# Two graph layers: layer 1's projections as three split products, four-head stacks, and one stage order per engine

## What was changed

- Layer 1's x, Wq, Wk and Wv are each cut into a high and a low F32R part, and every product of q1, k1 and v1 becomes three: high x high, low weight or low x against the other's high. ScalarE copies the high part of x, VectorE takes the difference (new stage x1 on VectorE). The weights are cut once, for the first graph, out of a staging area in A1.
- v1's four steps are now two token blocks times two pairs of relations, 512 columns each, where they were four relations of two blocks.
- Layer 1's stacks Qs1 and Ks1 hold four heads in place of eight. The second half of the heads goes where the first was, after unit 3's maxima (first1_used), and the next graph's first half after unit 7's (second1_used). The columns of Wq and Wk and the entries of bq and bk are permuted on their way in, so that four heads are one chunk.
- The input x is loaded into xb itself, and zf0 shares oT0's memory.
- Each engine has an order of stages of its own.

```diff
-ORDER_TEXT = """
-S0.7/1 Z1/3 load_xT/0 v1.0/2 T0.6/1 T0.7/1 load_adj/0 W1/3 load_xTf/1 m1/2 S1.0/2 r1/3 A0.1/1 v1.1/2 o0/1 h1/2
-O0/1 v1.2/2 S1.1/2 v1.3/2 v0/0 N0/1 X1/3 T1.0/2 S1.2/2 S1.3/2 b1/2 L0.0/1 T1.1/2 L0.1/1 F0/1 F1.0/3 T1.2/2 k0/0
-Y0/1 F1.1/3 S1.4/2 T1.3/2 m0/0 q0/0 F1.2/3 S1.5/2 S1.6/2 T1.4/2 A1.0.0/2 A1.0.1/2 A1.0.2/2 A1.0.3/2 F1.3/3
-S1.7/2 R0.0/0 T1.5/2 S0.0/0 R0.1/0 F2.0/3 T1.6/2 F2.1/3 T0.0/0 S0.1/0 R0.2/0 h0/0 S0.2/0 F2.2/3 T1.7/2 R0.3/0
-T0.1/0 F2.3/3 load_adjT/1 T0.2/0 x1/1 A1.1.0/2 S0.3/0 R0.4/0 S0.4/0 r2/3 q1/1 R0.5/0 k1/1 T0.3/0 A1.1.1/2
-load_x/0 A1.1.2/2 S0.5/0 R0.6/0 T0.4/0 V1/2 A0.0/0 S0.6/0 Y1/3 e0/0 A1.1.3/2 R0.7/0 T0.5/0
-"""
+ORDER_TEXTS = {
+    "PE": """
+T0.4/1 A0.0/1 v1.1/2 R0.7/1 T0.5/1 S1.0/2 v1.2/2 T0.6/1 S1.1/2 v1.3/2 S1.2/2 T0.7/1 X1/3 S1.3/2 T1.0/2
+A0.1/1 F1.0/3 o0/1 T1.1/2 v0/0 F1.1/3 T1.2/2 N0/1 F1.2/3 S1.4/2 S1.5/2 T1.3/2 L0.0/1 S1.6/2 L0.1/1 k0/0
+T1.4/2 A1.0.0/2 A1.0.1/2 A1.0.2/2 A1.0.3/2 q0/0 F1.3/3 T1.5/2 S1.7/2 F2.0/3 T1.6/2 F2.1/3 R0.0/0 F2.2/3
+T1.7/2 R0.1/0 F2.3/3 T0.0/0 x1/1 A1.1.0/2 A1.1.1/2 R0.2/0 A1.1.2/2 q1/1 T0.1/0 R0.3/0 A1.1.3/2 k1/1 T0.2/0
+R0.4/0 Z1/2 v1.0/1 R0.5/0 T0.3/0 W1/2 R0.6/0
+""",
+    "DVE": """
+S0.3/1 R0.4/1 W1/3 S0.4/1 k1/2 R0.5/1 v1.0/2 S0.5/1 R0.6/1 r1/3 S0.6/1 R0.7/1 S1.0/2 v1.1/2 S0.7/1 S1.1/2
+X1/3 v1.2/2 v1.3/2 S1.2/2 S1.3/2 T1.0/2 O0/1 T1.1/2 N0/1 T1.2/2 S1.4/2 T1.3/2 S1.5/2 S1.6/2 F0/1 k0/0 Y0/1
+T1.4/2 q0/0 m0/0 T1.5/2 S1.7/2 T1.6/2 R0.0/0 V1/2 S0.0/0 T1.7/2 R0.1/0 m1/1 S0.1/0 x1/1 R0.2/0 r2/3 S0.2/0
+R0.3/0 q1/1 Y1/3
+""",
+    "ACT": """
+X1/3 o0/1 S1.2/2 F1.0/3 F1.1/3 S1.3/2 N0/1 S1.4/2 S1.5/2 S1.6/2 k0/0 F1.2/3 q0/0 F1.3/3 S1.7/2 S0.0/0 x1/1
+S0.1/0 T0.0/0 v0/0 q1/1 T0.1/0 S0.2/0 V1/2 k1/1 T0.2/0 S0.3/0 S0.4/0 T0.3/0 S0.5/0 T0.4/0 T0.5/0 S0.6/0
+S1.0/1 T0.6/0 S0.7/0 S1.1/1 T0.7/0
+""",
+    "POOL": """
+r1/2 O0/0 b1/1 e0/0 F0/0 Y0/0 X1/2 r2/2 Y1/2
+""",
+    "SP": """
+load_xT/0 load_adj/0 h1/2 k0/0 q0/0 h0/0 q1/1 k1/1 load_xTf/0 load_adjT/0 load_x/0 Y1/3
+""",
+}
...
-        wq1, wk1, wo1 = (sb(f"w{a}1_sb", [P, C, D]) for a in "qko")
-        wv1 = sb("wv1_sb", [P, R, C, D])
+        wo1 = sb("wo1_sb", [P, C, D])
+        wq1h, wq1l, wk1h, wk1l = (sb(f"w{a}1{b}_sb", [P, C, D], F32R) for a in "qk" for b in "hl")
+        wv1h, wv1l = (sb(f"wv1{b}_sb", [P, C, R, D], F32R) for b in "hl")
...
-        xT1 = sb("xT1", [P, C, N])
+        xh1, xl1 = (sb(a, [P, C, N], F32R) for a in ("xh1", "xl1"))
...
-        Qs1, Ks1 = (sb(a, [ST, Q, C, N], F32R) for a in ("Qs1", "Ks1"))
+        Qs1, Ks1 = (sb(a, [ST, Q, N], F32R) for a in ("Qs1", "Ks1"))
...
+            def stack4(parts, dst, done, half):
+
+                for k in range(Q // 2):
+                    q = Q // 2 * half + k
+                    for b, part in enumerate(parts):
+                        sp.dma_start(dst[DH * b:DH * b + DH, k:Q:2, :].bitcast(F32),
+                                     part[DH * q:DH * q + DH, :, :].bitcast(F32)).then_inc(done[half], 16)
...
             def h1(n):
                 sp.wait_ge(q1_ready, n + 1)
                 sp.wait_ge(k1_ready, n + 1)
-                stack((qh1, ql1, qh1), Qs1, q1_stacked, 1)
-                stack((kh1, kh1, kl1), Ks1, k1_stacked, 1)
+                sp.wait_ge(first1_used, n + 1)
+                stack4((qh1, ql1, qh1), Qs1, q1_stacked, 1)
+                stack4((kh1, kh1, kl1), Ks1, k1_stacked, 1)
...
                 act.wait_ge(xT1_psum, n + 1)
-                nc.scalar.copy(xT1[:, :, :], two(T1)).then_inc(xT1_ready, 1)
+                nc.scalar.copy(xh1[:, :, :], two(T1)).then_inc(xh1_ready, 1)
...
+            def x1_(n):
...
+                dve.wait_ge(xh1_ready, n + 1)
+                low(xl1, T1, xh1).then_inc(xl1_ready, 1)
...
             def S1_(n, u):
                 dve.wait_ge(scores1, n * U + u + 1)
+                if u % 4 == 3:
+                    nc.vector.memset(held[:, u:u + 1], 0.0).then_inc([first1_used, second1_used][u // 4], 1)
...
+            def split_mm(out_, highs, lows, first=True, last=True):
+
+                pairs = [p for (a, b), (al, bl) in zip(highs, lows) for p in ((a, b), (al, b), (a, bl))]
+                for k, (lhsT, rhs) in enumerate(pairs):
+                    done = mm(out_, lhsT, rhs, first and k == 0, last and k == len(pairs) - 1)
+                return done
...
+            def split_channels(bank_, wh, wl):
+                for o in range(2):
+                    cols = slice(P * o, P * o + P)
+                    last = split_mm(two(bank_)[:, o, :], [(wh[:, c, cols], xh1[:, c, :]) for c in range(C)],
+                                    [(wl[:, c, cols], xl1[:, c, :]) for c in range(C)])
+                return last
...
-                channels(S1, wq1, xT1).then_inc(q1_psum, 1)
+                split_channels(S1, wq1h, wq1l).then_inc(q1_psum, 1)
...
-                channels(G1, wk1, xT1).then_inc(k1_psum, 1)
+                split_channels(G1, wk1h, wk1l).then_inc(k1_psum, 1)
...
-                nodes([O1, T1][r % 2], [(xT1[:, c, :], wv1[:, r, c, :]) for c in range(C)]).then_inc(v1_psum, 1)
+                t, pair = r % 2, r // 2 * 2
+                tok = slice(P * t, P * t + P)
+                split_mm([O1, T1][r % 2][:, :],
+                         [(xh1[:, c, tok], wv1h[:, c, pair:pair + 2, :].rearrange("p r d -> p (r d)")) for c in range(C)],
+                         [(xl1[:, c, tok], wv1l[:, c, pair:pair + 2, :].rearrange("p r d -> p (r d)")) for c in range(C)])\
+                    .then_inc(v1_psum, 1)
```

More of the change, by code:

```diff
@@ L74 @@
-T0.1/0 F2.3/3 load_adjT/1 T0.2/0 x1/1 A1.1.0/2 S0.3/0 R0.4/0 S0.4/0 r2/3 q1/1 R0.5/0 k1/1 T0.3/0 A1.1.1/2
-load_x/0 A1.1.2/2 S0.5/0 R0.6/0 T0.4/0 V1/2 A0.0/0 S0.6/0 Y1/3 e0/0 A1.1.3/2 R0.7/0 T0.5/0
-"""
-ORDER = [(name.split(".")[0], *map(int, name.split(".")[1:]), int(lag))
-         for name, lag in (entry.split("/") for entry in ORDER_TEXT.split())]
-LAG = max(s[-1] for s in ORDER)
+ORDER_TEXTS = {
+    "PE": """
+T0.4/1 A0.0/1 v1.1/2 R0.7/1 T0.5/1 S1.0/2 v1.2/2 T0.6/1 S1.1/2 v1.3/2 S1.2/2 T0.7/1 X1/3 S1.3/2 T1.0/2
@@ L82, in graph_layers_kernel @@
+""",
+}
+ORDERS = {engine: [(name.split(".")[0], *map(int, name.split(".")[1:]), int(lag))
+                   for name, lag in (entry.split("/") for entry in text.split())]
+          for engine, text in ORDER_TEXTS.items()}
+LAG = max(s[-1] for order in ORDERS.values() for s in order)
 def graph_layers_kernel(nc, x, xT, adj, adjT, wfT, w, out):
@@ L115, in graph_layers_kernel @@
         bqs = sb("bqs", [P, C])
-        x_in = sb("x_in", [P, T, D])
         adj_in = sb("adj_in", [P, T, N], I32)
@@ L133, in graph_layers_kernel @@
         h0 = sb("h0", [P, T, D])
-        zf0 = sb("zf0", [P, C, N])
+        zf0 = oT0
         y0 = h0
@@ L154, in graph_layers_kernel @@
         x2T = at1
+        stage = A1[:, :, :, :, :].rearrange("p r q t n -> p (r q t n)")
+        wv1_in = stage[:, 0:C * R * D].rearrange("p (c r d) -> p c r d", c=C, r=R)
+        wq1_in, wk1_in = (stage[:, (C * R + C * a) * D:(C * R + C * a + C) * D].rearrange("p (c d) -> p c d", c=C)
+                          for a in range(2))
         r2 = sb("r2", [P, T, D])
@@ L195, in graph_layers_kernel @@
         ffn0_psum, y0_ready, y0g_ready, x1_ready = sem("ffn0_psum"), sem("y0_ready"), sem("y0g_ready"), sem("x1_ready")
-        xT1_psum, xT1_ready, x1b_ready = sem("xT1_psum"), sem("xT1_ready"), sem("x1b_ready")
+        xT1_psum, xh1_ready, xl1_ready, x1b_ready = sem("xT1_psum"), sem("xh1_ready"), sem("xl1_ready"), sem("x1b_ready")
+        w1h_ready, w1l_ready = sem("w1h_ready"), sem("w1l_ready")
         mask_ready = sem("mask_ready")
@@ L204, in graph_layers_kernel @@
         rT1_psum, at1_ready = sem("rT1_psum"), sem("at1_ready")
+        first1_used, second1_used = sem("first1_used"), sem("second1_used")
         wo1_psum, r1_ready, n1_ready, n1g_ready = sem("wo1_psum"), sem("r1_ready"), sem("n1_ready"), sem("n1g_ready")
@@ L219, in graph_layers_kernel @@
         late += [(x2b[:, 0, :], w["L1_gnn_b2"].partition_broadcast(P), rep_loaded)]
-        late += [(wq1[:, :, :], chunks(w["L1_gnn_Wq"]), wq1_loaded), (wk1[:, :, :], chunks(w["L1_gnn_Wk"]), wk1_loaded)]
-        late += [(wv1[:, r, :, :], chunks(w["L1_gnn_Wv"][r]), wv1_loaded) for r in range(R)]
+        late += [(wq1_in, chunks(w["L1_gnn_Wq"]), wq1_loaded), (wk1_in, chunks(w["L1_gnn_Wk"]), wk1_loaded)]
+        late += [(wv1_in[:, :, r, :], chunks(w["L1_gnn_Wv"][r]), wv1_loaded) for r in range(R)]
         late += [(bv[:, r, 0, :], w["L1_gnn_bv"][r].partition_broadcast(P), bv_loaded) for r in range(R)]
@@ L237, in graph, with run_stages, all_graphs @@
             return view[bass.ds(n, 1)].rearrange("g p t d -> (g p) t d")
-        def run_stages(stages, i):
-            for name, *k, lag in ORDER:
+        def run_stages(stages, i, order):
+            for name, *k, lag in order:
                 if name in stages and not (isinstance(i, int) and not 0 <= i - lag < G):
                     stages[name](i - lag, *k)
-        def all_graphs(stages, fori):
```

(95 more changed lines are left out.)

## What the kernel has to compute

```python
# layer 0
q, k, v = heads(x @ Wq), heads(x @ Wk), heads(x @ Wv)
e = einsum('whqd,whkd->whqk', q, k)
e = where(e >= 0, e, 0.2 * e)
attn = softmax(where(adj > 0, e, NEG))
h = layernorm(attn @ v, g1, b1)
x = layernorm(concat([h, x]) @ Wffn.T, g2, b2) + x
# layer 1
q = x @ Wq + bq
k = x @ Wk + bk
attn = softmax(q @ k.T / sqrt(32))                       # per head
for r in range(4):
    out += (attn * (adj == r)) @ (x @ Wv[r] + bv[r])     # per head
x = ln(x + out @ Wo + bo, g1, beta1)
x = ln(x + gelu(x @ W1 + b1) @ W2 + b2, g2, beta2)
```

## The kernel as it stood

| | us |
|---|---|
| median of 3 runs | 4062.09 |
| lowest, highest | 4061.2, 4062.29 |
| the profiled execution's own time | 4058.44 |
| its span | 4056.4 |

### One profiled run, no edit

One profiled execution on the slowest core, in us unless ns is written; L12 is line 12 of the kernel. 1 busy time (PEld: TensorE's weight loads), 2 busy tenths in 40 slices (PEclk: granted clock), 3 DMA queues, 4 the chain that ended last, 5 costly groups with the idle time before them and its releaser, 6 DMA issues. The chain is left out here.

```text
span 4056.4 us, 84893 instructions
## 1 busy us (share of the span) xinstructions
PE 3833.0 (94%) x27904; PEld 3066.3 (76%) x27904; DVE 3355.1 (83%) x7552; ACT 2452.9 (60%) x6398; POOL 850.2 (21%) x776
## 2 busy tenths in 40 slices
PE   5899999999999999999999999999999999999997
PEld 3677777777777777777777777777777777777775
DVE  3788888888888888888888888888888888888884
ACT  2556666666566566566566566666665665665662
POOL 0121212212212212212212212122122122122121
PEclk6999999999999999999999999999999999999999
DMA  4332332332232223223323323323322322232220
GB/s 119 78 85 65 81 86 66 79 85 69 76 81 76 75 73 82 77 70 82 80 67 82 83 65 81 85 66 79 85 69 76 80 76 75 73 82 78 70 68 24
DMA packets 260896, 309.45 MB, mean 76 GB/s; under 512 B 58368, under 2 KB 162304, under 8 KB 260864
## 3 DMA queue, kind: packets, MB, share of 16 engines
q1 hardware_dynamic: 258192, 309.03, 29.6%
q10 hardware_dynamic: 2672, 0.01, 0.0%
HBM read 90.71 MB, written 16.78 MB: 26 GB/s over the span
## 5 line engine op out<-in xcount | busy, mean ns | idle before, releaser
L654 DVE TENSOR_TENSOR A<-T,M 128x2048 f32<-128x2048 f32 x512 | 1170.4, 2286 | 289.5 <-PE O L703 192.8
L438 ACT ACTIVATE P<-P 128x256 f32<-128x256 f32 x1024 | 513.0, 503 | 374.4 <-DVE P L598 374.4
L772 PE MATMUL T<-ident,P 128*128 128x128 f32 x4096 | 629.9, 277 | 114.4 <-ACT PT L447 76.6
L772 PEld LDWEIGHTS T<-ident,P 128*128 128x128 f32 x4096 | 481.3, 142 | 227.6 <-ACT P L438 95.4
L703 PE MATMUL G<-at,w_sb 128*128 128x256 f32 x2048 | 494.6, 385 | 5.4 <-ACT gT L517 4.3
L703 PE MATMUL O<-A,V 128*32 128x256 f32 x8192 | 493.9, 382 | 0.7 <-DVE A L654 0.7
L703 PE MATMUL G<-w_sb,gT 128*128 128x256 f32 x2048 | 483.6, 379 | 0.9 <-ACT gT L517 0.9
L352 POOL TENSOR_TENSOR rs_b<-ve_b,minus_half 128x2 f32<-128x2 f32 x128 | 89.8, 701 | 1873.9 <-DVE ve_b L540 1873.9
L590 DVE CUSTOM_DVE_ANT_0 P<-S,negm 128x256 f32<-128x256 f32 x1024 | 392.6, 421 | 87.5 <-issue 86.8
L703 PE MATMUL S<-Ks,Qs 96*128 96x256 f32 x1536 | 391.0, 336 | 68.8 <-DVE P L590 42.0
L703 PEld LDWEIGHTS G<-at,w_sb 128*128 128x128 f32 x2048 | 385.3, 191 | 84.2 <-issue 25.9
(11 more groups left out here) (92 smaller groups left out, 6309.7 us busy)
## 6 DMA issues: line engine op xcount, KB each, us to landing
Ks<-kh SPq DMA_DIRECT2D x1024, 64.0 KB, 2.0
Qs<-qh SPq DMA_DIRECT2D x1024, 64.0 KB, 2.0
Ks<-kl SPq DMA_DIRECT2D x512, 64.0 KB, 2.0
Qs<-ql SPq DMA_DIRECT2D x512, 64.0 KB, 2.0
xT<-in_xT SPq DMA_DIRECT2D x64, 256.0 KB, 3.2
adj_in<-in_adj SPq DMA_DIRECT2D x64, 256.0 KB, 3.6
x_in<-in_x SPq DMA_DIRECT2D x64, 256.0 KB, 2.9
xTf<-in_xT SPq DMA_DIRECT2D x64, 256.0 KB, 4.3
```

What stands on the lines that cost most here:

```text
L438: last = nc.scalar.activation(pb[:, k, 0:N], pb[:, k, 0:N], ACT.Exp, bias=pb[:, k, N:N + 1], scale=-1.0, accum_out=sum0[:, t, h:h + 1])
L654: nc.vector.tensor_tensor(A1[:, :, q:q + 2, t, :], probs, mask, ALU.mult).then_inc(A1_ready, 1)
L772: last = nc.tensor.transpose(bank_[:, at:at + P], probs[:, k, P * j:P * j + P], ident[:, :])
```

## Forecast, written ahead of the run

The prediction took TensorE to bound the loop: 2.0 us a graph less work plus 0.4 us less idle, 2.4 us times 64 graphs, 154 us off, giving 3,905 us, 8 times in 10 between 3,850 and 3,985 us.

## Timing with the edit

Run time went down by 2.3%.

| | before | after |
|---|---|---|
| median, us | 4061.86 | 3969.37 |
| lowest, highest, us | 4061.2, 4062.29 | 3968.86, 3970.67 |
| ratio to before | | 0.9773 (0.9756 to 0.979) |
| span of the profiled execution, us | 4056.4 | 3967.1 |

The kernel is 92.5 us, 2.3%, faster. The forecast was 3,905 us; the measured time lies near the upper end of its range, 3,850 to 3,985 us.

What follows compares the result with a forecast made beforehand.

Steps and rivals of the forecast that it cites:

- TensorE bounds the loop: Steady loop before the change: TensorE busy 611.36 of 634.00 us, about 59.3 us of matmuls and 2.2 idle a graph.
- About 2.0 us a graph leave TensorE, 10.3 to 8.3 us: Layer 1's query, key and value projections: split products shorten them from 10.3 to 8.3 us a graph on TensorE.
- the 0.115 us of a pair's mean: Price of a 256-column split instruction in layer 1's projections: two start 0.23 us before their successor, 0.115 us each.
- VectorE stays under TensorE's work: One more subtraction and two small memsets take VectorE from 52.4 to about 53.2 us a graph, under TensorE's 57.2.
- over 92% of the period: VectorE's share of a graph's time, named in the way to the other side where it sits wrongly in the new orders.
- The reload of the stacks has about 10 us of matmuls ahead of it and is hidden: Between units 3 and 4, about 10 us of other matmuls precede the stacks' reload, so it was expected to be hidden.
- the strongest way to a slower kernel: VectorE misplaced in the orders or reload stalling TensorE at unit 4: 62.4 us a graph, about 4,120 us; slower: 0.07.
- The orders take 0.4 us of idle time a graph: An own order for each engine gains 0.4 of TensorE's 2.2 us idle a graph, partly waits for ScalarE and VectorE.

## Looking back

### Why the forecast had the direction right and the size too large

The kernel took 3,969 us where 3,905 us was forecast: 92 us gained of 157 expected. What made it faster is shown by runs that put the change together piece by piece, each one on top of the one before it (times are medians, and the kernel before is that of the set of runs with the next two rows):

| what is added | us | step |
|---|---|---|
| the kernel before | 4061.5 | |
| x loaded into xb, zf0 in oT0's memory, v1 in token blocks | 4064.2 | +2.7 |
| VectorE's subtraction for x's low part | 4087.1 | +22.9 |
| four-head stacks with a reload; the weights' low parts made at the start | 4209.0 | +121.9 |
| an own order for each engine | 4025.8 | -183.1 |
| split products (the kernel after) | 3969.4 | -56.5 |

Of the two steps that gain, the split products are the smaller one in either order of the steps: in the shared order they take the time from 4209.0 to 4143.1 us, 66 us. The orders give 174 us with split products and 183 us without. But most of that pays for what the change itself put in: the reload of the stacks (with the weights' low parts) and the subtraction cost 145 us as long as the engines keep the shared order. The main cause of the outcome is therefore the orders and the split together: split products alone, with the four-head stacks and the shared order, make the kernel slower than before (4143.1 us, 2.0%), and all of the change but the split products leaves it 0.9% faster (4025.8 us). What an own order for each engine would give the kernel before, with its eight-head stacks, no run shows.

Point by point:

- "TensorE bounds the loop": right. It is busy 3101 of 3200 us of the loop after, and the period of a graph fell by 1.47 us, times 64 the gain.
- "About 2.0 us a graph leave TensorE, 10.3 to 8.3 us": the direction is right, the size was off, and this is the step that failed. From the kernel before to the kernel after TensorE's work fell by 1.06 us a graph, 59.48 to 58.42; the missing 0.94 us times 64 are 60 of the 64 us of the miss. Two things took them. The first is the price of the projections of layer 1, which went from about 10.1 to 8.8 us. A split product was priced at the 0.115 us of a pair's mean; in a row of them it is 0.12 us for 256 columns and 0.23 us for 512, and the first one behind full-precision products or transposes costs 0.1 us more, so they took 8.8 us and not 8.3; before, q1 took 1.54 us where 1.72 was assumed. The second is the rest of TensorE's work, which the forecast left as it was and which rose by 0.2 us a graph. With full-precision products put back and nothing else, the time rose by 56.5 us, 0.88 us a graph: the projections took 1.30 us more and the other matmuls 0.37 us less. Those 0.37 us are a balance: in the kernel with the split products the transposes of P take 0.44 us more and the out-projection 0.29, and the scores 0.35 less. With the shared order the other matmuls differ the other way, 44.48 us with full-precision products and 44.11 with split ones, so it is no fixed price of split products. What it is was not isolated.
- "VectorE stays under TensorE's work": right. It is busy 2858 of 3200 us, 89%, 53.6 us a graph where 53.2 was forecast. (The forecast's own "over 92% of the period" does not follow from its numbers: 53.2 of 59.1 us is 90%.)
- "The reload of the stacks has about 10 us of matmuls ahead of it and is hidden": right for the orders of the kernel after, where 11.5 us lie between the last use of the first four heads and the first scores of the other four (unit 4), 1.3 us of them other waits, and TensorE does not wait there. Its 0.04 us a graph of waiting for stack DMAs stand at unit 0, at the reload for the next graph. It is the order that hides the reload. In the shared order the same reload took 9.3 us, TensorE waited 1.74 us a graph, and going back to eight-head stacks took 122 us off, 113 of them in the loop. The forecast named such a stall as the strongest way to a slower kernel, and with the shared order it came out that way.
- "The orders take 0.4 us of idle time a graph": the number was met, 1.98 to 1.59 us, but by luck, as the balance of larger terms. The orders took away 2.7 us of waits in all (4.29 us a graph with split products in the shared order, 1.59 with own orders): that of the reload, 1.74 us, the transposes' wait for ScalarE's copies, 1.49 us, and the scores' wait for VectorE, 0.59 us; and they made a new one.
- The forecast did not see the new wait. With the own orders GpSimd's additions x1b and xb come right behind its reciprocal square root, and xb runs while VectorE normalises h, both in SBUF. VectorE's two instructions then take 1.59 us in place of 0.73 us, and TensorE, which transposes h next, waits 0.79 us a graph. With the two additions moved ahead of GpSimd's reciprocal square root the pair took 0.72 us, the wait was gone, and the kernel took 3928.3 us, 41 us less. 0.79 times 64 is 51 us, so four fifths of the wait came back. Those 41 us are no part of the 64 us by which the forecast missed, as the 0.4 us of idle time were met with this wait in them; they are a gain that the kernel after leaves.

### What to carry to other kernels

A change that frees memory by using a buffer twice moves a wait into the order of the work: count the time that the reload takes from the last use to the next, here 9.3 us for twelve small DMAs, and place that much other work between them, or the gain goes there. Price a faster product from a row of the length that the kernel will run, with its first one apart, not from a pair. After engines get orders of their own, look in the group table for elementwise instructions whose mean grew though their shape did not, and at what GpSimd does at that moment.

### What the runs showed of the hardware

- One VectorE instruction, h<-h from SBUF to SBUF, 128x256 f32, takes 0.40 us alone and up to 1.28 us when it starts 0.15 us after a GpSimd addition of 1.27 us; the next one of the pair takes 0.40 us again. In all 54 graphs between 600 and 3,800 us it ended 0.15 us after GpSimd's instruction, and with the addition moved away it took 0.40 us. So it was held until about the end of GpSimd's instruction. The Trainium skill says as much in "SBUF — State Buffer", section "Who interferes with whom": only the port pair that VectorE shares with GpSimd contends, and it is an exclusive lock. The trace agrees, with 834 ns in the mean of the pair against 407 ns. The mask negm behaves alike: it runs into GpSimd's product x2b, ends 0.28 us after it, and takes 662 ns in place of 415.
- A stack DMA of 64 KB between partitions of SBUF takes some 0.6 us of its queue to issue: twelve of them took 7.7 us (2009.14 to 2016.81), more than the 1.5 us from the last issue to the first product that used them. The loads and the store of 256 KB in the same queue take 0.38 to 0.44 us each to issue, so it is not the bytes alone that set the length of the reload. That fewer and larger stack DMAs would shorten it, no run shows.
